# Local attention in a fused block: 64 score products with block-diagonal keys in place of 256, bias put into PSUM, tokens in halves

### What does this kernel compute?

```python
t = t + _L3_attn_ref(_ln_t(t), w_qkv, w_proj, b_proj, rel_bias)

def _L3_attn_ref(x, w_qkv, w_proj, b_proj, rel_bias):
    DIM, WS, H = 64, 16, 8
    HD = DIM // H
    SCALE = HD ** (-0.5)
    xw = x.reshape(B, nw, WS, C)
    qkv = jnp.einsum('bnwc,oc->bnwo', xw, w_qkv).reshape(B, nw, WS, 3, H, HD)
    q, k, v = (jnp.transpose(qkv[..., j, :, :], (0, 1, 3, 2, 4)) for j in range(3))
    attn = jnp.einsum('bnhqd,bnhkd->bnhqk', q, k) * SCALE
    pos = jnp.arange(WS)
    rel_idx = pos[None, :] - pos[:, None] + WS - 1
    attn = attn + rel_bias[rel_idx]
    attn = jax.nn.softmax(attn, axis=-1)
    out = jnp.einsum('bnhqk,bnhkd->bnhqd', attn, v)
    ...
```

### What was edited?

Queries and keys are packed: 32 of 128 rows hold four heads of 8 channels (a is the half of the heads, h the half of the tokens), so that q and k of all tokens fit in one bank each. For every key the four heads are then laid out block-diagonally: four copies of k with the rows of one head each, the others multiplied by 0 (`own_row`). One score product then has 32 queries as weights and 128 columns (4 heads of 32 keys), and there are 64 of them. Bias and mask are put into the four banks of the scores ahead, by a product of a tiled identity with the broadcast bias, and the scores are accumulated onto them. The transposed tokens are taken in two halves, with the work split over ScalarE and VectorE; the values are projected right behind q and k; the splits of the experts' weights 0 to 2 move later. "..." marks what is left out; removed runs of lines are those of the listing above.

```diff
...
 WS, AH, AD = 16, 8, 8
 KEYS, AG, QUADS = 32, 4, 4
 VW = AG * AD + AG
-QKV = 4 * P + C
+QKV = 7 * C
 FE = 16
 EPS = 1e-5
...
 PARTS_B = [("w_attn", C, C), ("triu", C, C), ("w_gat", C, GD), 
            ("att_row", P, 2 * GD), ("b_gat", P, GD), ("ln_gamma", P, GD), ("ln_beta", P, GD),
            ("order", P, FE), ("w1", C, NEXP * HID), ("b1", HID, NEXP), ("w2", HID, NEXP * C), ("b2", 1, NEXP * C)]
-PARTS_C = [("wq_pad", P, 2 * P), ("wk_pad", P, 2 * P), ("wv3", P, C), ("w_proj", C + 1, C),
-           ("window_bias", P, KEYS), ("window_mask", P, KEYS), ("gate", C + 1, FE), ("sel_gate", P, FE), ("fold", P, C)]
+PARTS_C = [("wq_pad", P, 3 * C), ("wk_pad", P, 3 * C), ("wv3", P, C), ("w_proj", C + 1, C),
+           ("window_bias", P, KEYS), ("window_mask", P, KEYS), ("gate", C + 1, FE), ("sel_gate", P, FE), ("fold", P, C), ("own_row", P, AG), ("eye_quads", P, P)]
 PARTS_D = [("fw12", P, 2 * FE * HID), ("fw3", HID, FE * C)]
...
             return CTw[:, 4 * M + e * 512:4 * M + (e + 1) * 512]
         def q3():
-            return part(0, 2 * M).rearrange("p (a n) -> p a n", a=2)
+            return part(0, HALF)
         def k3():
-            return part(2 * M, 2 * M).rearrange("p (a n) -> p a n", a=2)
+            return part(1024, HALF * AG).rearrange("p (n g k) -> p n g k", g=AG, k=KEYS)
         def vx():
...
         def near():
-            return part(16896, T * AH * KEYS).rearrange("p (i a g k) -> p i a g k", i=T, a=2, g=AG)
+            return part(16896, T * AH * KEYS).rearrange("p (r a i x) -> p r a i x", r=T // 2, a=2, i=2)
         def pT():
-            return part(14848, T * AH * KEYS).rearrange("p (i a q) -> p i a q", i=T, a=2)
+            return part(14848, T * AH * KEYS).rearrange("p (r a i q) -> p r a i q", r=T // 2, a=2, i=2)
         def scores_psum(r):
-            b = 4 * (r in (1, 2))
-            return ps[:, b:b + 4, 0:2 * 2 * KEYS]
+            b, c = 4 + 2 * (r // 2), (r % 2) * 2 * P
+            return ps[:, b:b + 2, c:c + 2 * P].rearrange("p a (x k) -> p a x k", k=KEYS)
         def values_psum(u, g):
...
                     last.then_inc(S("general_row_psum"), 1)
...
+            def transpose_twice(n, norm):
+                pe.wait_ge(S("nrm2"), norm)
                 for i in range(T):
...
             pe.wait_ge(S("t3"), 1)
...
+            keep_warm(mm, 14)
+            pe.wait_ge(S("nrm2"), 1)
+            for h in range(2):
+                for i in range(4 * h, 4 * h + 4):
+                    last = nc.tensor.transpose(ps[:, h, (i % 4) * P:(i % 4 + 1) * P], nrm2()[:, i, :], ident)
+                last.then_inc(S("turned_tokens"), 1)
+            keep_warm(mm, 5)
             pe.wait_ge(S("wqkv_lo"), 1)
+            pe.wait_ge(S("wbias"), 1)
+            for b in range(4):
+                mm(bank(4 + b), W("eye_quads")[32 * b:32 * b + 32, :], wbias()[32 * b:32 * b + 32, :].unsqueeze(1).to_broadcast([32, 16, KEYS]),
+                   start=True, stop=False, skip_group_check=True)
             for h in range(2):
+                pe.wait_ge(S("half_tokens"), h + 1)
+                if h == 1:
+                    pe.wait_ge(S("half_hi"), 3)
                 for k in range(2):
...
+                    for l in range(2):
+                        c = l * QKV + (3 * k + 1 - h) * C
+                        last = mm(bank(2 + k), WQr[:, c:c + P], tokens_r()[:, h * HALF:(h + 1) * HALF],
+                                  start=h + l == 0, stop=h + l == 2)
+            last.then_inc(S("qk3_psum"), 1)
+            for i in range(T):
+                for l in range(2):
+                    c = l * QKV + 6 * C
+                    last = mm(ps[:, 0, i * C:(i + 1) * C], tokens_r()[:, i * P:(i + 1) * P], WQr[:, c:c + C], start=l == 0,
+                              stop=l == 1)
+            last.then_inc(S("v3_psum"), 1)
+            def window_scores(pe, mm, h):
+                for i in range(4):
+                    for u in range(QUADS):
+                        for a in range(2):
+                            rows = slice(C * h + 32 * a, C * h + 32 * a + 32)
+                            n = i * P + 32 * u
+                            last = mm(ps[32 * u:32 * u + 32, 4 + 2 * h + a, i * P:(i + 1) * P], q3()[rows, n:n + KEYS],
+                                      k3()[rows, i * QUADS + u].rearrange("p g k -> p (g k)"), start=False, stop=True,
+                                      skip_group_check=True)
+                last.then_inc(S("s_psum"), 1)
+            def window_turn(pe, r):
+                pe.wait_ge(S("below_max"), r + 1)
+                if r == 3:
+                    pe.wait_ge(S("pT"), 1)
                 for q in range(4):
...
+                    last = nc.tensor.transpose(ps[:, (1, 2, 3, 1)[r], q * P:(q + 1) * P], near()[:, r, q // 2, q % 2], ident)
                 last.then_inc(S("sT_psum"), 1)
...
+                if h == 0:
+                    pe.wait_ge(S("v3_sb"), 1)
+                    pe.wait_ge(S("v3_half"), 1)
                 pe.wait_ge(S("pT"), 2 * h + 2)
...
                         for u in range(QUADS):
-                            last = mm(ps[32 * u:32 * u + 32, h, c:c + VW], pT()[:, i, a, 32 * u:32 * u + 32],
+                            last = mm(ps[32 * u:32 * u + 32, 4 * h, c:c + VW], pT()[:, i // 2, a, i % 2, 32 * u:32 * u + 32],
                                       vx()[:, QUADS * i + u, a, :], start=True, stop=True)
...
             window_scores(pe, mm, 0)
-            pe.wait_ge(S("q3_sb"), 2)
-            pe.wait_ge(S("k3_sb"), 2)
+            pe.wait_ge(S("k3_half"), 1)
             window_scores(pe, mm, 1)
...
             for r in range(T // 2 - 1):
                 window_turn(pe, r)
-            pe.wait_ge(S("biased"), 4)
             window_values(pe, mm, 0)
...
                 for i in range(4 * h, 4 * h + 4):
-                    last = nc.tensor.transpose(ps[0:C, 2 + h, (i % 4) * P:(i % 4 + 1) * P], nrm[:, i, :], ident)
+                    last = nc.tensor.transpose(ps[0:C, 5 + h, (i % 4) * P:(i % 4 + 1) * P], nrm[:, i, :], ident)
                 last.then_inc(S("o3T_psum"), 1)
...
                 for i in range(4 * h, 4 * h + 4):
-                    last = mm(ps[:, 4 + h, (i % 4) * C:(i % 4 + 1) * C], nrmT[:, i * P:(i + 1) * P], W("w_proj"),
+                    last = mm(ps[:, h, (i % 4) * C:(i % 4 + 1) * C], nrmT[:, i * P:(i + 1) * P], W("w_proj"),
                               start=True, stop=True)
...
             keep_warm(mm, 14)
-            transpose_twice(2)
+            transpose_twice(1, 2)
             keep_warm(mm, 4)
             pe.wait_ge(S("nrmT4_sb"), 1)
             for i in range(T):
...
                                   start=l == 0, stop=l == 1)
                     last.then_inc(S("fhid_psum"), 1)
-            pe.wait_ge(S("tokens_r"), 4)
+            pe.wait_ge(S("tokens_r"), 2)
             f_hidden(pe, mm, 0)
             pe.wait_ge(S("ldiff"), 1)
             f_hidden(pe, mm, 1)
...
             act.wait_ge(S("wc_in"), 16)
             nc.scalar.copy(WQr[:, 0:QKV], WC[:, 0:QKV]).then_inc(S("wqkv_hi"), 1)
...
             for h in range(2):
...
+                c = slice(h * HALF, (h + 1) * HALF)
+                act.wait_ge(S("turned_tokens"), h + 1)
+                nc.scalar.copy(tokens_hi()[C:P, c], ps[C:P, h, :]).then_inc(S("half_hi"), 1)
+            nc.scalar.copy(tokens_r()[0:C, HALF:M], bank(1, rows=C)).then_inc(S("half_hi"), 1)
+            act.wait_ge(S("qk3_psum"), 1)
+            nc.scalar.mul(q3(), bank(2), float(AD) ** -0.5).then_inc(S("q3_sb"), 1)
+            for g in range(AG):
+                last = fn(k3()[0:C, :, g, :], ps[0:C, 3, :].rearrange("p (n k) -> p n k", k=KEYS), ACT.Copy, scale=W("own_row")[0:C, g:g + 1])
+            last.then_inc(S("k3_sb"), 1)
             act.wait_ge(S("v3_psum"), 1)
...
             last.then_inc(S("v3_sb"), 1)
+            def weights_hi(k):
+                raw, hi, _ = fw_part(k)
+                nc.scalar.copy(hi, raw).then_inc(S("fw_hi"), 1)
+            def turned_exp(act, r):
+                act.wait_ge(S("sT_psum"), r + 1)
+                fn(pT()[:, r].rearrange("p a i q -> p (a i q)"), bank((1, 2, 3, 1)[r]), ACT.Exp).then_inc(S("pT"), 1)
+            for r in range(T // 2):
+                turned_exp(act, r)
             act.wait_ge(S("wd_in"), 32)
             weights_hi(0)
...
             for h in range(2):
                 act.wait_ge(S("o3T_psum"), h + 1)
-                nc.scalar.copy(nrmT[0:C, h * HALF:(h + 1) * HALF], bank(2 + h, rows=C)).then_inc(S("o3T_sb"), 1)
-            for k in range(2, 5):
+                nc.scalar.copy(nrmT[0:C, h * HALF:(h + 1) * HALF], bank(5 + h, rows=C)).then_inc(S("o3T_sb"), 1)
+            for k in range(1, 5):
                 weights_hi(k)
             nc.scalar.copy(selr[:, :], W("sel_gate")).then_inc(S("selr"), 1)
-            act.wait_ge(S("twice_psum"), 2)
+            act.wait_ge(S("twice_psum"), 1)
             nc.scalar.copy(nrmT[0:C, :], bank2(0, C)).then_inc(S("nrmT4_sb"), 1)
```

(99 more changed lines are left out.)

### What did one profiled run look like?

How to read it: one execution, slowest core, us unless ns; L and a number is a source line. 1 busy time by engine, 2 the same in 40 slices (tenths; PEclk the granted TensorE clock), 3 DMA queues, 4 the chain that set the end, 5 groups by cost and what they waited for, 6 DMA issues and landing times.

```text
span 284.7 us, 4874 instructions
## 1 busy us (share of the span) xinstructions
PE 215.7 (76%) x1858; PEld 159.7 (56%) x1861; DVE 202.2 (71%) x637; ACT 97.2 (34%) x171; POOL 61.0 (21%) x58
## 2 busy tenths in 40 slices
PE   3970494679674599999996076678599899999973
PEld 0740463578663467555674035667385588888850
DVE  1399988899989944239856954666838678788762
ACT  1221116531005342500020113074335376766750
POOL 6000000000030200000002050001200188878880
PEclk9999999659557557999965579757956999999999
DMA  6600001000000000000000090000000000000001
GB/s 244 275 0 1 0 0 60 1 1 2 0 3 0 0 2 2 1 0 2 0 2 5 0 355 13 5 5 5 1 0 0 0 2 0 0 1 3 0 0 37
DMA packets 1722, 7.33 MB, mean 26 GB/s; under 512 B 160, under 2 KB 800, under 8 KB 1312
## 3 DMA queue, kind: packets, MB, share of 16 engines
q1 hardware_dynamic: 1696, 6.98, 6.7%
HBM read 6.72 MB, written 0.26 MB: 25 GB/s over the span
## 4 chain that ended last, share of the span: by engine, by line
DVE 39%; PE 30%; POOL 17%; issue 8%; ACT 4%; DMA 1%; POOLq 1%; SPq 0%; DVEq 0%; ACTq 0%
POOL FHr L496 13%; POOL small L461 4%; PE ps L591 4%; PE ps L517 3%; DVE key L1334 2%; DVE big L1101 2%; PE ps L535 2%; PE ps L582 2%; PE ps L884 2%; DVE small L1277 2%; DVE CT L1091 1%; DVE big L1105 1%; DVE shared L1334 1%; PE ps L789 1%; PE ps L681 1%
## 5 line engine op out<-in xcount | busy, mean ns | idle before, releaser
L496 POOL TENSOR_TENSOR FHr<-big,FHr 128x512 fp32r<-128x512 f32 x32 | 41.3, 1293 | 31.8 <-ACT FHr L1059 31.8
L461 POOL TENSOR_TENSOR small<-small,halfneg 128x8 f32<-128x8 f32 (+1 forms) x6 | 11.0, 1835 | 151.4 <-DVE small L1282 57.4
L884 PE MATMUL ps<-N4r,FW12r 128*128 128x512 f32 x128 | 36.7, 412 | 0.2 <-DVE N4r L1636 0.2
L1730 DVE TENSOR_TENSOR big<-ps,big 128x512 f32<-128x512 f32 x32 | 22.0, 691 | 10.4 <-ACT big L1065 10.4
L884 PEld LDWEIGHTS ps<-N4r,FW12r 128*128 128x128 f32 x128 | 25.0, 197 | 6.6 <-DVE N4r L1636 0.7
L1065 ACT ACTIVATE big<-ps 128x512 f32<-128x512 f32 x32 | 19.1, 598 | 16.4 <-PE ps L884 16.3
L1725 DVE TENSOR_TENSOR big<-ps,big 128x512 f32<-128x512 f32 x32 | 21.7, 682 | 0.7 <-PE ps L910 0.7
L543 PE MATMUL ps<-FHr,FW3r 128*128 128x512 f32 x64 | 20.3, 399 | 1.9 <-POOL FHr L496 1.9
L591 PE MATMUL ps<-big 128*128 128x392 bf16 x128 | 21.4, 329 | 0.0
L535 PE MATMUL ps<-zeros_h 128*128 128x512 bf16 x46 | 13.4, 446 | 9.5 <-DVE tok L1604 9.2
L1059 ACT CAST FHr<-big 128x512 fp32r<-128x512 f32 x32 | 19.6, 613 | 1.0 <-DVE big L1725 1.0
(11 more groups left out here) (322 smaller groups left out, 430.2 us busy)
## 6 DMA issues: line engine op xcount, KB each, us to landing
shared<-edges SPq DMA_DIRECT2D x2, 1024.0 KB, 6.2
CT<-wd SPq DMA_DIRECT2D x1, 2048.0 KB, 7.5
WB<-wb SPq DMA_DIRECT2D x1, 634.0 KB, 9.1
WA<-wa SPq DMA_DIRECT2D x1, 547.5 KB, 8.0
big<-wd SPq DMA_DIRECT2D x1, 512.0 KB, 8.4
shared<-wc SPq DMA_DIRECT2D x1, 400.0 KB, 2.9
X<-x SPq DMA_DIRECT2D x1, 256.0 KB, 3.7
out<-x SPq DMA_DIRECT2D x1, 256.0 KB, 3.1
```

Source lines behind the costliest of these rows:

```text
L461: nc.gpsimd.tensor_tensor(rstd[0:rows, 0:cols], vareps[0:rows, 0:cols], halfneg[0:rows, 0:cols], ALU.pow).then_inc(S("rstd"), 1)
L496: return nc.gpsimd.tensor_tensor(lo, full, hi.bitcast(F32), ALU.subtract)
L884: last = mm(bank(3 * (n % 2) + k), FW12[:, l, c:c + HID], tokens_r()[:, h * HALF:(h + 1) * HALF], start=l == 0, stop=l == 1)
L1730: V.tensor_tensor(fungated(n), bank(3 * (n % 2) + 1), fsil(n), ALU.mult).then_inc(S("fhid_u"), 1)
```

### How fast was the old version?

| what | value |
|---|---|
| time, median of 3 runs | 283.96 us (283.57 to 287.65) |
| the profiled execution's own time | 286.5 us |
| its span | 284.7 us |
| busy share of the span: PE, PEld, DVE, ACT, POOL | 76%, 56%, 71%, 34%, 21% |
| chain that ended last: DVE, PE, POOL, issue, ACT | 39%, 30%, 17%, 8%, 4% |
| mean granted clock of TensorE | 0.825 |
| local attention, first transpose to the end of the residual add | 168.56 to 200.79 us |

### What was expected?

One serial stretch of 32.2 us, with TensorE, VectorE and ScalarE waiting for one another, was taken as the limit; projections 175, scores 178, first half 181.8, last step 188.5, add 194.1, 6.7 us sooner: 277.2 us, range 274 to 281.

### What happened to the run time?

New time over old: 0.977, so faster.

| | before | after |
|---|---|---|
| median time | 285.2 us | 278.5 us |
| ratio after / before, 95% interval | | 0.977 (0.972 to 0.982) |
| span of the profiled execution | 284.7 us | 274.2 us |
| stretch: first transpose of the tokens to the end of the residual add | 168.56 to 200.79 = 32.2 us | 168.44 to 193.38 = 24.9 us |
| instructions | 4874 | 4120 |

A forecast was written before the change was run, and what follows sets the result against it.

The forecast's parts named there:

- the last softmax step: End of the four softmax steps on VectorE: forecast near 188.5 us, with two passes of 0.69 us per step.
- time saved in this serial stretch: Transposes to residual add, 32.2 us: the add starts what lies behind, so time saved should reach the end nearly whole.
- the value copies: ScalarE's twelve value copies, 3.1 us, leave the path; 1.2 us of value copies stay between VectorE's softmax steps.
- the smaller number of score products: Score products on TensorE: 256 fall to 64, each with four times the columns and only two row quarters in turn.
- Their half: First half of the scores on TensorE: 32 products in pairs, 3.8 us, there at 181.8 us.
- the rival that they do not overlap at all: Score products: a half takes 7.6 us, the second ends past 193 us, kernel 285 us; no separate chance given.
- The first step: Start of the softmax steps on VectorE: follows the first half of the scores, forecast there at 181.8 us.
- The 2.0 us: Behind the last softmax step: turn, exponential and last products add 2.0 us.
- The tail behind it: From the last products to the end of the residual add: 3.8 us, as before (196.96 to 200.79).
- Projections: Query and key projections: last half of tokens ready near 171.3 us, products about 2.0 us, end at 175 against 176.93.
- the four bias products: On TensorE ahead of the projections: 3.8 us in a row, about 1 us if the four row quarters overlap.
- The dropped pass of VectorE: Softmax steps: two passes of 0.69 us per step instead of three, 5.5 us for four steps.

### Why the time came out as predicted, by two errors that cancel

**The main cause.** Two limits of the softmax steps went at once: the stops of TensorE among its 512 short score instructions, which are 128 now, and the wait for the value projection and its copies, which are made early now. With 512 score instructions put back into the changed kernel (on the same packed data, in an order that keeps the array's places in turn), TensorE stops for 2.14, 1.91 and 1.91 us, the stretch goes from 24.9 to 29.8 us, and the kernel from 0.977 to 0.996 of the time before. Each burst between two stops is 256 instructions (128 product instructions and their weight loads). The mechanism, a supply of instructions that is slower than short products, is inferred and not shown by itself: a packet in the instruction queue about every 3.5 us is the only DMA traffic there, and over the whole execution the pages list this queue so, before and after the change (packets, MB, share):

```profile
q8 instruction: 16, 0.26, 0.4%
```

```profile
q8 instruction: 13, 0.21, 0.3%
```

A packet is then some 16 KB, and three packets fewer go with 754 instructions fewer (4874 and 4120), about 250 each. No run changed the supply itself. The Trainium skill, "Runtime: NRT & Kernel Launch", section "Instruction fetch mechanics", says that instructions come in 16 KiB blocks of 256, and that the cost of crossing a block is mostly hidden. The trace agrees with the size of the block; it does not bear out that the cost is hidden, since 256 short instructions ran in 1.55 us and the next ones came 1.9 us later.

**Neither part alone brings the gain.** Two limits of nearly the same length lay side by side in the kernel before. With the value projection and copies simply taken out of it, it ran at 1.003 of its time, because the stops then showed in full. With the values projected late in the changed kernel it ran at 0.994: fewer instructions alone are worth 0.6%. With 512 instructions and early values it ran at 0.996. Together they gave 2.3%. Undoing the early values costs 4.5 us of the stretch, 1.3 of them by an output projection that ran at the half clock in that profile; putting the 512 instructions back costs 4.9. So the two effects must not be added up.

**The total.** Forecast were 277.2 us and a stretch 6.7 us shorter; measured were 278.5 us, 6.7 us less by the medians, and a stretch 7.3 us shorter. That the sum agrees so closely is luck: the last softmax step ended 3.6 us sooner than forecast, and the part behind it took 2.9 us longer. Whether the gain is over 2% the interval leaves open (1.8% to 2.8%). The claim that time saved in this serial stretch reaches the end nearly whole is in line with the medians. What the prediction gave the gain to was partly right: it let the value copies leave the path, and they are needed there. But it booked the smaller number of score products as no gain at all, only their greater width as a cost, and their number is one of the two causes.

**The score products were mis-sized.** Their half was put at 3.8 us, from a product of 512 columns at 0.95 us and pairs that overlap; it took 1.34 us. At the same price 32 products one after another are 7.6 us, so they ran as if more than five overlapped, and the rival that they do not overlap at all (285 us in total) was far off. The first step started at 178.2 instead of 181.8 us, and the last one ended at 184.9 instead of 188.5.

**The part behind the softmax was mis-sized the other way.** It was put at 5.6 us from the last step to the add (188.5 to 194.1), of two terms, 2.0 and 3.8, that make 5.8; it took 8.5. The 2.0 us for transposes, exponential and last weighted values had no row behind them: that way took 4.0 us in the kernel before (192.96 to 196.96) and 3.9 now (184.91 to 188.80). The tail behind it was put at its 3.8 us of before and took 4.6. TensorE's granted clock had fallen to 0.50 (1.2 GHz) at about 177.6 us, after 1.4 us in which it waited for the spread keys and 0.8 us of score products, and stayed there until about 191.3. With filler products that held the clock at 1.00 the whole part took 7.0 us. So 1.5 us are the clock, as far as this run shows (the fillers themselves stand for 0.75 us in its chain, so it may be more), and the rest of the error, some 1.4 us, is time in which TensorE, ScalarE and VectorE wait for one another on a way that the sum had no rows for.

**What the sum did not have.** The prediction compared columns, passes and copies, and never priced the "issue" time: the row of the score products before the change listed 2.3 us of idle time with that word, and the chain of waits before the change had one stop of 2.12 us at 178.9 us:

```profile
178.32 0.58 PE ps L800 x28
178.90 2.12 issue
181.02 1.05 PE ps L800 x53
```

That was the visible part; the other stops lay under the wait for the value copies, as the kernel before without them shows: it stops for 2.17, 1.00 and 1.90 us.

**The smaller terms held.** Projections were put at an end of 175 us and ended at 173.75, because the four bias products overlapped (1.1 us, not 3.8). Scores were put at 178 us and began at 176.8. The dropped pass of VectorE was priced at 2.8 us for four steps; with that pass put back and the bias products removed, the third step ended only 1.1 us later, and the kernel was as fast (0.976). No run undid the tokens in halves alone: the projections end 3.2 us sooner, but the first softmax step starts at 178.2 us before and after.

### What carries over to other kernels?

Where an engine runs hundreds of very short instructions, count the instructions as well as the work, and look for "issue" in the idle time of their row: here 256 such instructions came no faster than about every 3.5 us. Such stops can hide under other waits, so taking away the visible wait alone may bring nothing, as it did here (1.003); test the removal before building it. And look up the granted clock before a stretch of many hand-overs is priced: here it stood at 0.50 from 177.6 to 191.3 us, and the part behind the softmax took 1.5 us more than with the clock held at 1.00.

### What did the runs show of the hardware that was not expected?

- TensorE ran 128 short product instructions with their weight loads in 1.55 us and then none for 1.9 us, twice in a row and once more after a first burst of 150 (a stop of 2.1 us), with one packet in the instruction queue for each burst. That the supply of instructions set this is the nearest reading; it was not tested by itself.
- Four products of 32 x 32 in a row on the same place of the array took 30 ns per instruction (512 in 15.6 us), and 12 ns (128 in 1.55 us) when the eight places took turns, both at a granted clock of 0.50. The same work in 128 instructions of 128 columns took 2.87 us in all, mostly at 0.50.
- Four f32 products of 32 rows and 512 columns, each on another row quarter and bank, took 1.1 us together, where two of 128 rows and 512 columns took 1.9 us, both at a granted clock of 1.00.
